# A decoder layer on one core: maxima moved by one wide transpose and a row transfer, a norm moved to ScalarE, a folded block maximum, keys built on GpSimd

**Profile.** The page is one execution under the profiler, slowest core; times in us unless marked ns, Lnnn a source line. Parts: engine busy times, 40 slices in busy tenths (PEclk is TensorE's granted clock), DMA queues, the critical chain, the costliest instruction groups (busy, mean ns, idle before and its releaser), DMA issues.

```text
span 298.8 us, 5402 instructions
## 1 busy us (share of the span) xinstructions
PE 271.9 (91%) x1692; PEld 165.7 (55%) x1707; DVE 265.3 (89%) x665; ACT 222.8 (75%) x364; POOL 149.3 (50%) x226
## 2 busy tenths in 40 slices
PE   6898899989788999999999999999789988998887
PEld 2665467557536664677566756675346353534443
DVE  3899988998889989998999899989995999889993
ACT  4121376586888889998999899989988998875551
POOL 4828243164715647674767475735554344522321
DMA  6940033003013000201220112011000101000111
GB/s 220 386 103 5 0 71 98 12 12 89 0 29 105 0 2 7 56 2 46 67 59 1 45 64 60 2 41 53 17 1 2 35 1 36 2 2 0 37 35 37
DMA packets 13229, 13.74 MB, mean 46 GB/s; under 512 B 3464, under 2 KB 10504, under 8 KB 12936
## 3 DMA queue, kind: packets, MB, share of 16 engines
q1 hardware_dynamic: 12768, 12.60, 14.0%
q10 hardware_dynamic: 432, 0.79, 0.7%
HBM read 9.84 MB, written 2.10 MB: 40 GB/s over the span
## 4 chain that ended last, share of the span: by engine, by line
PE 51%; DVE 24%; ACT 14%; issue 6%; DMA 2%; POOL 2%; ACTq 0%; DVEq 0%; POOLq 0%
PE bank L2032 9%; PE bank L2072 8%; PE bank L2059 8%; DVE am L1339 5%; DVE nm L1252 4%; PE bank L1989 3%; PE bank L1963 3%; PE bank L2138 3%; ACT p_sb L835 3%; PE bank L2113 3%; DVE wam L1339 2%; ACT xT L828 2%; ACT y_sb L849 2%; PE bank L2111 2%; DMA p_sb<-in_wq 2%
## 5 line engine op out<-in xcount | busy, mean ns | idle before, releaser
L1252 DVE TENSOR_REDUCE nm<-bank 128x4 f32<-128x512 f32 x128 | 84.3, 681 | 9.8 <-PE bank L2032 9.3
L835 ACT ACTIVATE p_sb<-bank 128x512 f32<-128x512 f32 x128 | 71.9, 600 | 11.7 <-PE bank L2059 10.8
L2032 PE MATMUL bank<-kbd,xT 96*128 96x512 f32 x128 | 57.1, 462 | 5.8 <-DVE nm L1252 3.2
L2059 PE MATMUL bank<-xT,kbd 104*128 104x512 f32 x128 | 53.8, 441 | 2.9 <-ACT p_sb L835 1.7
L497 POOL TENSOR_SCALAR ve<-mv 128x2 f32<-128x2 f32 (+1 forms) x36 | 12.7, 352 | 65.6 <-DVE mv L1213 60.2
L2032 PEld LDWEIGHTS bank<-kbd,xT 96*128 96x128 f32 x128 | 23.8, 188 | 20.9 <-DVE nm L1252 11.0
L2059 PEld LDWEIGHTS bank<-xT,kbd 104*128 104x128 f32 x128 | 23.4, 189 | 18.5 <-ACT p_sb L835 11.6
L2072 PE MATMUL bank<-p_sb,va_sb 128*32 128x512 f32 x256 | 32.9, 602 | 0.1
L1339 DVE TENSOR_REDUCE am<-g_sb 128x32 f32<-128x1024 bf16 x16 | 30.3, 1895 | 0.9 <-ACT g_sb L855 0.9
L828 ACT ACTIVATE xT<-bank 8x1024 fp32r<-8x1024 bf16 x16 | 16.2, 1013 | 13.4 <-PE bank L2045 13.1
L504 POOL TENSOR_TENSOR rs<-ve,nhalf 128x2 f32<-128x2 f32 (+1 forms) x36 | 24.6, 684 | 3.0
(11 more groups left out here) (125 smaller groups left out, 595.2 us busy)
## 6 DMA issues: line engine op xcount, KB each, us to landing
xt_sb<-in_xt SPq DMA_DIRECT2D x8, 256.0 KB, 3.0
x_sb<-in_x SPq DMA_DIRECT2D x8, 256.0 KB, 2.9
out_dram<-o_sb SPq DMA_DIRECT2D x7, 256.0 KB, 2.2
k_sb<-in_ctx SPq DMA_DIRECT2D x8, 192.0 KB, 2.8
kbd<-k3r SPq DMA_DIRECT2D x28, 48.0 KB
x_all<-in_w SPq DMA_DIRECT2D x1, 1024.0 KB, 5.3
w_raw<-in_w SPq DMA_DIRECT2D x1, 1024.0 KB, 7.6
p_sb<-in_wkv ACTq DMA_DIRECT2D x2, 256.0 KB, 4.4
```

The costliest lines, as they stand in the source:

```text
L835: sc.activation(p_sb[:, k, :], bankB[k % 2][:, :], ACT.Exp, scale=SCORE_SCALE).then_inc(s_ex, 1)
L1252: ve.tensor_reduce(nm[:, b, u, g, :], bankA[(2 + k + 11 * b) % 2][:, :].rearrange("p (k t) -> p k t", k=KU), AX.X, ALU.max, negate=True).t ...
L2032: mm(bankA[(2 + k + 11 * b) % 2][:, :], xT[0:MR, b, u, g, :], kbd[p % 2][0:MR, b, u, :, :].rearrange("r k t -> r (k t)"), start=True, stop ...
L2059: mm(bankB[k % 2][:, :], kbd[p % 2][0:MR + 2 * KU, b, u, kk, :], xT[0:MR + 2 * KU, b, u, :, :].rearrange("r g s -> r (g s)"), start=True, ...
```

**Starting point.**

| what | value |
|---|---|
| time, median of 3 | 300.63 us |
| the profiled execution, its time and its span | 300.56 us, 298.8 us |
| busy: TensorE, VectorE, ScalarE, GpSimd | 271.9, 265.3, 222.8, 149.3 us |
| shares of the chain that ended last: TensorE, VectorE, ScalarE | 51%, 24%, 14% |
| granted TensorE clock, all stretches | 1.00 |
| starts, in that chain, of the ScalarE copy of the maxima in three successive pairs | 153.05, 183.01, 213.02 us |
| VectorE, bf16 inputs: product of 128x512, sum of 128x256, block maximum of 128x256 | 425, 290, 420 ns |
| VectorE, the three scale steps of a weight's quarter (eight of each) | 171, 194, 257 ns |
| a 256 KB store, issue to landing | 2.2 us |

**Computes.**

```python
x = _layernorm(x + _L0_attn_ref(x, Wq, Wk, Wv, Wo), axis=-1)
# softmax attention: 8 key heads of width 8, 4 query heads on each
scores = einsum('bkgsd,bktd->bkgst', qh, kh) / scale
weights = softmax(scores, axis=-1)
out = einsum('bkgst,bktd->bkgsd', weights, vh)
x = _layernorm(x + out, axis=-1)
# feed-forward
def mx_quant(x):                      # blocks of 32 along the contraction
    amax = max(abs(xb), axis=-1)
    scale = exp2(floor(log2(amax)) - 6)
    return clip(round(xb / scale), -128, 127) * scale
h = mx_layernorm(bf16_round(x), ln_w, ln_b)
h = mx_gelu(bf16_round(mx_quant(h) @ mx_quant(W1).T + b1))
h = bf16_round(mx_quant(h) @ mx_quant(W2).T + b2)
x = _layernorm(x + bf16_round(bf16_round(x) + h), axis=-1)
```

**Patch.**

- For the pairs 1 to 6 the two bf16 parts of a batch's maxima lie in one tile of 72 columns (64 used). One transpose replaces eight; ScalarE copies 64x128 to a tile `mT`, and a transfer places it as eight rows of `xT`. The first and the last pair keep the old way.
- The bf16 output of the second norm is written by ScalarE (`norm2_xb`) in the pairs 0 to 6, in place of VectorE.
- The block maximum of the hidden layer takes four steps: clear the sign bits, fold the halves twice with a maximum, reduce what is left.
- The keys have one buffer, and GpSimd places them for all pairs by four products a pair; the transfers, the second buffer and its memset are gone.
- The block scales of the two weights are computed for a whole weight at once, after its four maxima.
- The order of operations is new on every engine, in the head, the step and the tail; the unused TensorE multiplications that fill gaps are placed anew.

```diff
+FOLDS = 3
+GSTEPS = QSTEPS + FOLDS
+MAGNITUDE = 0x7FFF
...
+    MW = 2 * KU * U * (D // (KV * DH))
...
-        kbd = [sb(f"kbd{n}", [P, PB, U, KU, P], F32R) for n in range(2)]
+        kbd = sb("kbd", [P, PB, U, KU, P], F32R)
...
+        edge = lambda p: p == 0 or p == NP - 1
+        mx = sb("mx", [P, PB, MW + 2 * KU], BF16)
+        mT = sb("mT", [MW, PB, P], F32R)
...
+        def max_part(p, b, a):
+            if edge(p):
+                return m2[:, b, :, :, a, :]
+            return mx[:, b, 0:MW].rearrange("p (a k u g) -> p a u g k", a=2, k=KU, u=U)[:, a, :, :, :]
...
 # SyncE
-            def keys(p):
-                sp.wait_ge(s_k3r, 2 * p + 2)
...
-                for k in range(KU):
-                    sp.dma_start(kbd[p % 2][k:MR:KU, :, :, k, :].bitcast(F32), k3r[k:MR:KU, :, :, :].bitcast(F32)).then_inc(s_kbd, 16)
+            def max_rows(p, b):
+                sp.wait_ge(s_mtc, 2 * p + b + 1)
+                sp.wait_ge(s_sbm, 16 * (p - 1) + 8 * (b + 1))
+                sp.dma_start(xT[MR:MR + 2 * KU, b, :, :, :].rearrange("r u g s -> r (u g s)").bitcast(F32),
+                             mT[:, b, :].bitcast(F32)).then_inc(s_mrow[b], 16)
...
 # GpSimd
-            def first_keys(b, u):
+            def keys(p, b, u):
...
+                if later(p) and u == 0:
+                    pool.wait_ge(s_sbm, 16 * (p - 1) + 8 * (b + 1))
                 gp.tensor_tensor(
-                    kbd[0][0:MR, b, u, :, :],
+                    kbd[0:MR, b, u, :, :],
                     k3r[:, b, u, :].bitcast(F32).unsqueeze(1).to_broadcast([MR, KU, P]),
...
 # ScalarE
             def maxT(p, b):
                 act.wait_ge(s_mtp, 2 * p + b + 1)
+                if not edge(p):
+                    if p > 1:
+                        act.wait_ge(s_mrow[b], 16 * (p - 1))
+                    sc.activation(mT[:, b, :], bankA[b][0:MW, :].bitcast(BF16)[:, 0:P], ACT.Copy).then_inc(s_mtc, 1)
+                    return
...
+            def norm2_xb(p, b):
+                act.wait_ge(s_nb2, 2 * p + 2)
+                sc.activation(batch_of(xb_all, p, b), r2_sb[:, b, :], ACT.Identity, bias=nb2[:, 1, b:b + 1],
+                              scale=rs2[:, b:b + 1]).then_inc(s_xb, 1)
...
 # VectorE
+            def weight_scales(n, i):
+
+                am, scale, inv = wam[:, n, :], wsc[:, n, :], win[:, n, :]
...
             def quantise_g(p, b, i):
...
+                mag = gz2[:, b, :]
+                half = F >> i
+                if i == 0:
+                    last = ve.tensor_scalar(mag.bitcast(U16), g_sb[:, b, :].bitcast(U16), MAGNITUDE, None, ALU.bitwise_and)
+                elif i < FOLDS:
+                    last = ve.tensor_tensor(mag[:, 0:half], mag[:, 0:half], mag[:, half:2 * half], ALU.max)
+                else:
+                    rows = F >> (FOLDS - 1)
+                    last = ve.tensor_reduce(am2[:, b, :], mag[:, 0:rows].rearrange("p (i k) -> p k i", k=NBF), AX.X, ALU.max)
+                last.then_inc(s_q2[b], 1)
...
             def step(p, on):
                 if on[3]:
                     maxima(p[3], 1, 1)
-                if on[4]:
-                    norm2(p[4], 0)
-                    norm2(p[4], 1)
...
 # TensorE
             def maxT(p, b):
...
+                if not edge(p):
...
+                    dst = bankA[b][0:MW + 2 * KU, :].bitcast(BF16)[:, 0:P]
+                    tp(dst, mx[:, b, :], idb[:, :]).then_inc(s_mtp, 1)
+                    return
...
             def scores_b(p, b, k):
...
                 if k == 0:
-                    pe.wait_ge(s_mtc, 2 * p + b + 1)
+                    if edge(p):
+                        pe.wait_ge(s_mtc, 2 * p + b + 1)
+                    else:
+                        pe.wait_ge(s_mrow[b], 16 * p)
...
             def step(p, on):
...
                 if on[3]:
                     weigh(p[3], 0, 1)
+                if on[2]:
+                    x1T(p[2], 0, 0)
+                if on[3]:
+                    maxT(p[3], 1)
                 if on[5]:
                     ffn_down(p[5], 0)
...
                 if on[3]:
                     weigh(p[3], 1, 0)
                     weigh(p[3], 1, 1)
+                if on[2]:
+                    x1T(p[2], 1, 0)
                 if on[4]:
                     ffn_up(p[4], 1, 0)
                 if on[3]:
                     values_back(p[3], 1)
+                if on[2]:
+                    maxT(p[2], 0)
                 if on[4]:
                     ffn_up(p[4], 1, 1)
-                if on[2]:
-                    maxT(p[2], 0)
-                    x1T(p[2], 1, 0)
```

More of the change, by code:

```diff
@@ L217, in decoder_kernel @@
         s_biasc = sem("bias_steps")
+        s_wm = [sem(f"weight{n}_maxima") for n in range(2)]
+        s_wb = [sem(f"weight{n}_block_steps") for n in range(2)]
         s_wc = [[sem(f"weight{n}_steps{j}") for j in range(4)] for n in range(2)]
@@ L248, in decoder_kernel @@
         s_mtc = sem("maxT_copied")
+        s_mrow = [sem(f"max_rows_placed{b}") for b in range(PB)]
         s_sbm = sem("scores_less_max")
@@ L1088, in tail @@
                 hidden(5, 1, 0)
+                x1T(7, 1, 0)
+                hidden(5, 1, 1)
                 maxT(7, 0)
-                x1T(7, 1, 0)
+                gelu(5, 1)
                 x1T(7, 1, 1)
-                hidden(5, 1, 1)
-                gelu(5, 1)
                 exps(7, 0, 0)
                 exps(7, 0, 1)
+                norm2_xb(6, 0)
                 exps(7, 0, 2)
@@ L1453, in head @@
-                quantise_weight(0, 1, 4)
-                quantise_weight(0, 3, 4)
-                quantise_weight(0, 0, 2)
-                diagonal_rows(1)
-                quantise_weight(0, 3, 5)
+                first_norm1(1)
+                maxima(0, 0, 4)
+                first_x1_high(1)
+                residual1(1)
+                maxima(0, 0, 5)
+                weight_scales(0, 1)
+                maxima(0, 0, 6)
+                weight_scales(0, 2)
+                moments(1, 0, r1_sb[:, 0, :], st1, s_r1, 2 * 1 + 1, s_st1)
@@ new lines, in head @@
+                maxima(0, 0, 7)
+                first_x1_low(1)
+                max_high(0, 0)
+                weight_scales(0, 3)
+                max_low(0, 0)
+                k_times_v(2, 0)
+                moments(1, 1, r1_sb[:, 1, :], st1, s_r1, 2 * 1 + 2, s_st1)
+                weight_maxima(1, 3)
+                quantise_weight(0, 3, 0)
+                k_times_v(2, 1)
+                mean_var(1, 0, st1, mv1, s_st1, s_mv1)
+                mean_var(1, 1, st1, mv1, s_st1, s_mv1)
+                quantise_weight(0, 0, 0)
@@ L1481, in head @@
-                residual1(2)
+                quantise_weight(0, 0, 1)
+                quantise_weight(1, 3, 0)
+                diagonal_rows(1)
+                quantise_weight(0, 2, 0)
+                quantise_weight(0, 3, 1)
+                quantise_weight(0, 2, 1)
+                residual1(2)
+                denominators(0, 0)
+                moments(2, 0, r1_sb[:, 0, :], st1, s_r1, 2 * 2 + 1, s_st1)
+                mean_var(2, 0, st1, mv1, s_st1, s_mv1)
+                attention(0, 0, 0)
@@ L1635, in step @@
                     quantise_h(p[4], 5)
+                if on[2]:
+                    maxima(p[2], 0, 0)
+                if on[4]:
                     quantise_h(p[4], 6)
                 if on[2]:
-                    maxima(p[2], 0, 0)
                     maxima(p[2], 0, 1)
                 if on[3]:
-                    attention(p[3], 0, 1)
+                    denominators(p[3], 0)
                 if on[2]:
@@ L1658, in step @@
                 if on[2]:
+                    maxima(p[2], 0, 6)
                     maxima(p[2], 0, 7)
@@ L1669, in step @@
                 if on[4]:
-                    quantise_g(p[4], 0, 1)
+                    quantise_g(p[4], 0, 2)
+                if on[2]:
+                    max_low(p[2], 0)
+                if on[4]:
+                    quantise_g(p[4], 0, 3)
+                if on[3]:
+                    denominators(p[3], 1)
+                if on[4]:
+                    quantise_g(p[4], 0, 4)
                 if on[1]:
@@ L1689, in step @@
                 if on[4]:
-                    quantise_g(p[4], 0, 5)
+                    quantise_g(p[4], 0, 7)
+                if on[1]:
+                    mean_var(p[1], 1, st1, mv1, s_st1, s_mv1)
+                if on[2]:
+                    maxima(p[2], 1, 0)
+                if on[4]:
                     quantise_g(p[4], 1, 0)
@@ L1701, in step @@
                 if on[3]:
+                    moments(p[3], 1, r2_sb[:, 1, :], st2, s_r2, 2 * p[3] + 2, s_st2)
+                if on[4]:
+                    quantise_g(p[4], 1, 3)
+                if on[3]:
                     mean_var(p[3], 1, st2, mv2, s_st2, s_mv2)
                 if on[4]:
-                    quantise_g(p[4], 1, 3)
-                    quantise_g(p[4], 0, 6)
                     quantise_g(p[4], 1, 4)
-                if on[2]:
```

(101 more changed lines are left out.)

1102 lines of the change are left out of this document (520 added, 582 removed).

**Forecast.** No single engine was taken to own the 30.0 us middle pair; a shorter step buys most on VectorE. Middle 5 us, first third 2 and end 1.3, together 8 to 9, gave 291.5 us, range 284 to 299.

**Outcome.** The edit saved 2.9% of the run time.

The changed kernel takes 291.74 us, the median of four runs from 291.20 to 292.82, against 300.71 us for the kernel before (four runs, 300.57 to 300.85). The ratio is 0.9706, with a 95% interval from 0.9675 to 0.9738. The profiled execution has a span of 289.6 us, against 298.8 before.

The account below looks back on a forecast made before the run.

Parts of the forecast that it names:

- 5 us into the middle: Middle pairs: a pair falls from 30.0 to about 29.1 us, 5 us over some five full pairs.
- 2 us into the first third: First third: whole-weight scales in place of quarters take some 3.5 us less on VectorE, of which 2 are counted.
- 1.3 us into the end: End of the kernel: four block maxima in a row on the chain, worth 1.3 us.
- VectorE falls from 28.2 to about 26.7 us a pair: Middle pair: VectorE saves 0.7 us by the block maximum in four steps and 0.8 by the norm leaving.
- ScalarE, forecast to be that with 27.3: Middle pair: ScalarE loses 1.5 us of maxima copies, gains 1.2 of norm, falls to 27.3 and becomes the busiest.
- the 0.8 us a pair that were forecast: Middle pair, VectorE: the bf16 norm, twice 0.41 to 0.45 us, leaves and saves another 0.8.
- not 0.7: Middle pair, VectorE: the block maximum, twice 1.9 us, becomes four steps estimated at 1.56, saving 0.7 us.
- Its last step was priced by a reduction of 256 elements: Block maximum on VectorE: fourth step, on 256 elements, estimated at 0.42 us from an op of the same width.
- GpSimd's four products free: Middle pair: GpSimd, with 11 us free, gains four 1.03 us key products and stays near 23 us.
- 1.8 us idle beside the busiest engine: Middle pair: if the 1.8 us idle beside the busiest engine stays, a pair takes about 29.1 us.
- The slower side: Whole kernel: slower, chance 0.18, most strongest from latency of the maxima's transfer; about 318 us if exposed.
- most of the latency was hidden: Maxima to scores: the new order starts the transposes earlier, so most of the 2.2 us transfer is expected hidden.

Follow-up runs that it names:

- narrow maxima: The change with eight narrow transposes a batch and the ScalarE copy of 8x1024 for all pairs, no row transfer; 301.74 us, ratio 1.0002.
- wide maxima alone: The kernel before, in its old order, with the wide transpose, the 64x128 copy and the row transfer for pairs 1 to 6; 328.41 us, ratio 1.0954.

**Why the time was forecast and its parts were not.**

**The main cause.** The change gains 9 us, 291.7 us against 300.7, by the new order together with the lighter operations. The order alone loses: with all the old operations in the new order the kernel took 324.6 us, and with the new order of the head alone 304.5 us. Of the lighter operations only the wide transpose with its transfer was run in the old order, and it took 328.4 us; what the others give in the old order was not measured. In the new order, putting back one thing alone, the eight narrow transposes a batch with their ScalarE copy (301.7 us), the bf16 norm on VectorE (301.6 us) or the one block maximum (308.4 us), takes the whole gain away or more. These losses don't add up to the gain, so no share of it belongs to one operation.

**What each half does.** The early lead is the order's: in all eight kernels with the new order of the head the exponentials of the first pair of batches end at 49.1 to 53.0 us, at 50.7 even with every old operation, against 57.1 before. The lighter operations keep it: at the end of the third pair the change stands at 107.9 us against 115.8. With the narrow maxima, the one block maximum or the norm on VectorE it is 110.1 to 114.2 us, with the weight scales by quarters 109.7, with the keys placed by transfers 105.8. The two kernels with all the old operations stand at 118.0 and 117.9, behind the kernel before.

**The total, 291.5 us forecast and 291.7 measured, was right by terms that erred both ways.** The forecast put 5 us into the middle (five pairs at 0.9 us, which make 4.5), 2 us into the first third and 1.3 us into the end. The three make 8.3 us, and the forecast took 9.1 off. Measured were 7.9 us by the end of the third pair, 0.9 us over the fourth to sixth, or 0.3 a pair, and 0.4 us in all that follows. That the total came out within 0.3 us is luck.

**The step that failed: VectorE falls from 28.2 to about 26.7 us a pair.** It rose to 28.6 (28.91 us of 30, in a pair of 29.7), and stayed the busiest; ScalarE, forecast to be that with 27.3, came to 26.7. Moving the norm saved the 0.8 us a pair that were forecast, but the folded block maximum saved 0.2 us in a middle pair (3.64 us for 3.83) and not 0.7. Its last step was priced by a reduction of 256 elements to 8 maxima, 420 ns; the one here leaves 32 maxima and took 579. The Trainium skill's page "VectorE: DVE Perf Modes", section "Rules for kernel authors", calls the reduction the slowest VectorE operation and advises to restructure where one is hot; the trace agrees in part, as two folds of 416 and 289 ns remove three quarters of the elements, but the reduction left took 579 ns, not a quarter of 1895.

Three further costs were not in the forecast. The two bf16 parts of the maxima, written in the layout of the wide transpose, cost 257 and 301 ns, where they were 183 and 188: 0.4 us a pair. The scale step of 128x16 took 0.96 us beside a key product of GpSimd and 0.17 us otherwise: 0.8 us a pair. The product of the quantised input took 1.05 us in the middle pairs in place of 0.43, where the new order starts it during a GpSimd addition: 0.6 us a pair. (The steps overlap somewhat in the trace, so these sums are larger than the rise of VectorE's busy time.) The Trainium skill's page "SBUF — State Buffer", section "Who interferes with whom", says of VectorE and GpSimd instructions that contend for their shared port pair that whoever issues first gets it for the whole instruction, and that the other blocks; the trace agrees, with a step of 0.28 us that took 2.42 us and ended behind two key products. The forecast had GpSimd's four products free because GpSimd was idle 11 us a pair. With the keys placed by transfers instead the kernel took 289.7 us, 2.6 us less by the ratios to the kernel before; in the trace it is 2.1 us, all won by the end of the first pair, the length by which that one step of 2.42 us was stretched: there VectorE is busy 29.7 of 30 us. In the middle the scale step was back at 0.17 us, but the product of the quantised input took 1.39, and a pair took 29.7 us as with the change.

**The step that was missing: an engine's order counts beside its load.** The forecast summed busy time and left 1.8 us idle beside the busiest engine. But in each pair there is a chain from the last row maximum of a batch to the first score that uses it. Its time in us for the two batches of the fourth to sixth pair, read from the traces:

| kernel | first batch | second batch | a pair |
|---|---|---|---|
| before | 5.8 | 2.9 | 30.0 |
| the change | 5.0 | 4.1 | 29.7 |
| change, narrow maxima | 5.1 | 5.3 | 31.1 |
| change, one block maximum | 5.9 | 4.1 | 31.1 |
| change, norm on VectorE | 5.4, 6.5, 5.0 | 4.1 | 30.9, 31.9, 30.9 |
| new order, old operations | 5.9 | 5.3 | 33.7 |
| before, wide maxima alone | 7.2 | 4.4 | 34.0 |

In the new order 1.3 us more of this chain goes with 1.4 us a pair for the narrow maxima, and 0.9 with 1.4 for the one block maximum, which puts 1.88 us ahead of the two small steps that the transposes wait for: TensorE's weight load waits 1.3 us a pair for them there, 0.4 us in the change. So the fold seems worth its interruptions more than its speed: its four steps let those two steps pass between them. One reduction placed behind the two steps was not run, so that rival stands. The chain is not all: with the norm on VectorE the sixth pair has the change's 5.0 and 4.1 us and takes 30.9 us, and with all old operations 2.1 us more of it go with 4.0 us a pair.

**The first third.** The 2 us counted for the weight scales were about right: doing them by quarters again costs 1.4 us by the ratios, whose intervals overlap, and 1.8 us in the trace. The other 6 us were not forecast. They come from the new order of the head, with the lighter operations that keep its lead; the forecast had weighed the order only as a way to hide the transfer.

**The slower side was priced about right and judged rightly.** The forecast took a transfer of 2.2 us exposed in twelve batches, 26 us, which with 9 us saved made 318 us. With the wide maxima alone in the old order, without the rest that saves, the kernel lost 27.8 us, and TensorE's weight loads stood idle 27.9 us for the transfer, 2.3 us a batch. In the change they stood idle 5.0 us for it in the whole execution. So most of the latency was hidden, as was forecast. One reason is seen in the traces: in the kernel before, the first of the two parts of the maxima began 2.55 us after the start of the statistics ahead of it, behind the one block maximum, and in the change 1.45 us after, so that the chain of the first batch takes 5.0 us with a transfer in it and took 5.8 without; that of the second grew from 2.9 to 4.1.

**What stays open.** Which wait makes the third pair stall first when old operations stand in the new order was not isolated. In four kernels (all old operations, the new head alone, the narrow maxima, the one block maximum) the TensorE clock is at half for 6.8 us, from 92 to 96 us on. With the one block maximum TensorE stood idle 3.2 us, until 92.8 us, for the copy of the transposed queries. There the scores were 3.0 us behind the change when the clock had just fallen, at that time, and 5.5 us when it had risen again. With the narrow maxima they were 2.5 us behind and then 5.2. So about 2.5 us of these losses lie in the stretch at half clock; what the same waits would have cost at the full clock is not shown. In the fourth to sixth pair the clock is at full in all the kernels but the one with the wide maxima alone, so the other pair lengths there owe it nothing.

**What to carry to other kernels.**

Where several engines are above 90% busy and each runs a fixed order, price a change by which waiting step it moves, and not only by the sum of engine time. A long step ahead of a short one that others wait for is paid on every turn (here 0.9 us of chain a pair), and splitting it let the short one pass even though it got hardly faster. In this kernel a new transfer in place of engine work was a loss until the order was made for its latency, so time the two together. Before work is moved to an idle GpSimd, look which VectorE steps will run beside it.

**What the runs showed of the hardware that was not expected.**

- One VectorE step can stand behind several GpSimd instructions in a row: 2.42 us for a step of 0.28, across the rest of a 0.38 us one and two products of together 2.03 us.
- The product of the quantised input with its scale, 427 ns before, took 766 ns in the mean with the change and 975 ns with the key transfers. In the four pairs of each trace in which it started while a GpSimd addition ran, it ended 0.28 us after that addition, and took 943 to 1239 ns and 1379 to 1396 ns; where the addition started after it, it took 424 to 427.
- Not every VectorE step is held up so: in the change the reduction of 128x512 bf16 to 128x16 took 0.69 us in the six pairs in which it ran beside a key product, and 0.69 in the one in which it didn't.
- The granted TensorE clock fell to half, from 2.4 to 1.2 GHz, for 6.8 us from 207.9 us on in the change. All four of its runs show a mean clock of 0.98 to 0.99. The profiled execution of the kernel before stayed at 1.00, and so did 29 of its 33 runs beside the experiments; the four with less, 0.98 to 0.99, took 301.8 to 304.6 us. The stretches about the fall in the change, by engine:

```profile
201.00:206.00 5.00, 3.69 (x20) 2.07 (x18) 4.90 (x20) 4.31 (x7) 3.26 (x6) 1.00 0.08 20
206.00:211.00 5.00, 3.49 (x15) 2.33 (x15) 4.97 (x14) 4.33 (x9) 3.96 (x9) 0.69 0.02 3
211.00:216.00 5.00, 4.45 (x17) 1.65 (x16) 4.91 (x14) 5.00 (x10) 3.56 (x5) 0.63 0.15 52
216.00:221.00 5.00, 5.00 (x47) 3.56 (x47) 1.99 (x7) 3.95 (x9) 3.55 (x3) 1.00 0.03 7
```

  TensorE was busy 3.69 us from 201 to 206 us, and then 2.86 of the 5 us that end at the fall. Eight transposes take 1.03 us at the lower clock and 0.62 us at the full one.
